# Fourth attention: softmax weights multiply the context first, keys stay plain fp32

**Profiler page.** The page is one execution under the profiler, slowest core; times in us unless marked ns, Lnnn a source line. Parts: engine busy times, 40 slices in busy tenths (PEclk is TensorE's granted clock), DMA queues, the critical chain, the costliest instruction groups (busy, mean ns, idle before and its releaser), DMA issues.

```text
span 566.5 us, 10048 instructions; the slowest of 8 cores (552.0 to 566.5 us)
## 1 busy us (share of the span) xinstructions
PE 473.6 (84%) x3800; PEld 348.3 (61%) x3831; DVE 380.7 (67%) x752; ACT 305.4 (54%) x626; POOL 232.9 (41%) x268
## 2 busy tenths in 40 slices
PE   2999789987669994888888886969898989968996
PEld 1554668866458452466666664447656869958885
DVE  4456487668585975799999992839643236327996
ACT  3466336534424532799999997346654256324441
POOL 2301246622302000466666665487754310034771
PEclk9999899999668885588889997779999989998999
DMA  7992000009400008930000000000062030000000
GB/s 191 281 315 50 1 1 1 1 14 304 151 1 1 1 0 244 334 100 3 2 2 2 3 3 1 1 0 1 2 221 93 1 135 34 2 1 0 1 1 20
DMA packets 7944, 35.71 MB, mean 63 GB/s; under 512 B 2557, under 2 KB 3877, under 8 KB 6104
## 3 DMA queue, kind: packets, MB, share of 16 engines
q1 hardware_dynamic: 7896, 35.06, 20.2%
HBM read 34.79 MB, written 0.26 MB: 62 GB/s over the span
## 4 chain that ended last, share of the span: by engine, by line
PE 53%; DVE 23%; issue 10%; ACT 8%; POOL 4%; DMA 2%; SPq 1%; DVEq 0%; POOLq 0%
PE ps L376 8%; DVE arena_a L1520 4%; PE ps L1095 3%; PE ps L1369 3%; ACT arena_a L1582 3%; PE ps L1106 3%; DVE arena_c_r L564 3%; PE ps L2247 3%; PE ps L2254 2%; PE ps L2209 2%; PE ps L1635 2%; PE ps L1292 2%; PE ps L1990 2%; PE ps L660 2%; DMA ctxT<-in_ctxT 2%
## 5 line engine op out<-in xcount | busy, mean ns | idle before, releaser
L1520 DVE TENSOR_SCALAR_CACHE_REDUCE arena_a<-ps,arena_c 128x1024 bf16<-128x1024 f32 x64 | 83.9, 1310 | 6.8 <-PE ps L1626 4.0
L454 POOL TENSOR_TENSOR arena_c_r<-arena_a,arena_c_r 128x512 fp32r<-128x512 f32 x33 | 43.0, 1305 | 108.1 <-ACT arena_c_r L444 107.5
L1582 ACT ACTIVATE arena_a<-ps,arena_c 128x1024 f32<-128x1024 f32 x64 | 76.4, 1194 | 3.0 <-DVE arena_a L1520 3.0
L376 PE MATMUL ps<-arena_c_r 128*128 128x256 f32 (+1 forms) x378 | 68.3, 322 | 0.9 <-DVE arena_c_r L564 0.9
L376 PEld LDWEIGHTS ps<-arena_c_r 128*128 128x128 f32 x378 | 53.5, 200 | 6.0 <-DVE arena_c_r L564 1.1
L1635 PE MATMUL ps<-ident_hf,arena_a 128*128 128x128 f16 x512 | 42.5, 231 | 16.0 <-ACT arena_c L1484 9.5
L1635 PEld LDWEIGHTS ps<-ident_hf,arena_a 128*128 128x128 f16 x512 | 32.4, 103 | 35.1 <-POOL arena_a L1470 25.4
L1626 PE MATMUL ps<-arena_c 128*128 128x512 bf16 x98 | 36.7, 437 | 4.9 <-ACT arena_c L1554 2.7
L1470 POOL TENSOR_SCALAR arena_a<-arena_a,arena_c 128x1024 f32<-128x1024 f32 x32 | 35.8, 1119 | 3.1
L1470 POOL TENSOR_SCALAR arena_a<-arena_a 128x1024 f32<-128x1024 f32 x32 | 33.5, 1046 | 2.5
L1647 PEld LDWEIGHTS ps<-arena_c 128*128 128x128 f16 x512 | 28.7, 96 | 5.0 <-issue 3.5
(11 more groups left out here) (335 smaller groups left out, 1137.9 us busy)
## 6 DMA issues: line engine op xcount, KB each, us to landing
arena_a<-in_m_wa SPq DMA_DIRECT2D x1, 2176.0 KB, 9.4
arena_a<-in_m_wb SPq DMA_DIRECT2D x1, 2176.0 KB, 16.0
arena_b<-in_m_w SPq DMA_DIRECT2D x1, 2176.0 KB, 9.3
ctxT<-in_ctxT SPq DMA_DIRECT2D x2, 1024.0 KB, 12.4
arena_a<-in_m_wa SPq DMA_DIRECT2D x1, 2048.0 KB, 12.9
arena_a<-in_m_wb SPq DMA_DIRECT2D x1, 2048.0 KB, 19.8
arena_a<-in_m_w SPq DMA_DIRECT2D x1, 2048.0 KB, 24.8
arena_a<-in_ctx SPq DMA_DIRECT2D x1, 2048.0 KB, 9.8
```

The source lines that it names most:

```text
L376: m = nc.tensor.matmul(to, a, b, start=start and n == 0, stop=stop and n == 2, **kw)
L454: nc.gpsimd.tensor_tensor(w_l[:, b % DEEP], wab[:, :, :, b * P:(b + 1) * P], w_h[:, b % DEEP], ALU.subtract).then_inc(rests, 1)
L1520: nc.vector.tensor_scalar(scaled, score(i, half), nsq[:, j, h:h + 1], start, ALU.mult, ALU.min, accum_out=bias[:, i % 2, half:half + 1]).t ...
L1582: nc.scalar.activation(part(n, half, ex), score(n, half), ACT.Exp, scale=sq[:, j, h:h + 1], bias=bias[:, n % 2, half:half + 1], accum_out= ...
```

**Starting point.**

| | before |
|---|---|
| median of 3 runs | 575.95 us (573.65 to 579.65) |
| profiled execution's own time | 568.27 us |
| its span on the slowest core | 566.5 us |
| TensorE matmul busy in the span | 473.6 us (84%) |
| VectorE busy | 380.7 us (67%) |
| ScalarE busy | 305.4 us (54%) |
| GpSimd busy | 232.9 us (41%) |
| windows of core 6: quantised FFN | 355.2 to 414.4 us |
| first query projection, first scores, last result | 431.0, 455.9, 503.4 us |

**Reference program.**

```python
...
# context: 16 tiles of 128 rows x 256; 16 query heads, 4 key/value heads, head size 128
q = (hidden_states @ Wq).reshape(B, S, N_HEADS, HEAD_DIM)
k = (encoder_hidden_states @ Wk).reshape(B, S_enc, N_KV_HEADS, HEAD_DIM)
v = (encoder_hidden_states @ Wv).reshape(B, S_enc, N_KV_HEADS, HEAD_DIM)
q = rms_norm(q, q_norm_w)
k = rms_norm(k, k_norm_w)
k = jnp.repeat(k, groups, axis=2)
v = jnp.repeat(v, groups, axis=2)
scores = jnp.einsum('bqhd,bkhd->bhqk', q, k) * scale
probs = jax.nn.softmax(scores, axis=-1)
out = jnp.einsum('bhqk,bkhd->bqhd', probs, v)
out = out.reshape(B, S, N_HEADS * HEAD_DIM)
return out @ Wo
...
x = x + _L2_ffn_ref(...)    # quantised FFN, the layer before
x = x + _L3_xattn_ref(_layernorm(x, axis=-1), ctx_2048, L3_xattn_Wq, ...)
x = x + _L3_ffn_ref(...)
```

**Patch.** The parts in fp32r go, with their rounding and their rests; all keys are plain fp32 matmuls into two banks, and VectorE scales them straight out of PSUM into one of three buffers. No values are projected from the context. Softmax weights multiply the untransposed context (loaded as `a3_ctx`), 256 columns for two batches and two halves of the width, and after each four groups the value weights multiply that product, 512 columns at a time; ScalarE and VectorE share the copies. Keys 14 and 15 are made after queries 0 and 2. Some steps of the quantised FFN move to later key tiles. The diff, cut to its core:

```diff
-                eng.wait_ge(on, 1)
-                weights3_rest(eng)
-                context3_rest(eng, FIRST3)
...
-                weights3_round(eng, (pv, N))
+                eng.wait_ge(pv, N)
                 scratch = A[:, A_WORDS - 1280:A_WORDS - 256].bitcast(F16)
                 sizes_scalar(0, scratch)
-                context3_round(eng, FIRST3)
-                eng.wait_ge(atr, 1)
+                eng.wait_ge(tt, HALVES * N + 1)
                 nc.scalar.activation(aT, ps[:, 0, :].rearrange("p (k t) -> p k t", k=KB), ACT.Copy).then_inc(acp, 1)
...
-                      3: [(gate_value, 0)], 4: [(hidden, 0), (ternary, 2, 0)], 5: [(quantised, 0), (ternary, 2, 1)],
-                      6: [(ternary, 2, 2), (gate_value, 1)], 7: [(hidden, 1), (quantised, 1)], 10: [(result, 0), (result, 1)]}
+                      3: [(gate_value, 0)], 4: [(hidden, 0)], 5: [(ternary, 2, 0), (quantised, 0)], 6: [(ternary, 2, 1)],
+                      7: [(ternary, 2, 2), (gate_value, 1)], 8: [(hidden, 1)], 9: [(quantised, 1)], 10: [(result, 0), (result, 1)]}
...
-        a3_wk, a3_wv, a3_wq, a3_wo = W3([KB, G3 * P]), W3([KB, G3 * P]), W3([KB, H3 * P]), W3([H3, D])
-        a3_in = load(4, sem("a3_weights"), (a3_wk, d["a3_wk"]), (a3_wv, d["a3_wv"]), (a3_wq, d["a3_wq"]), (a3_wo, d["a3_wo"]))
+        a3_wk, a3_wq = W3([KB, G3 * P]), W3([KB, H3 * P])
+        W3.at[0] = 6144
+        a3_wo = W3([H3, D])
+        a3_wv = ctxT[:, 0, 0:KB * G3 * P].rearrange("p (k e) -> p k e", k=KB)
+        a3_in = load(4, sem("a3_weights"), (a3_wk, d["a3_wk"]), (a3_wq, d["a3_wq"]), (a3_wo, d["a3_wo"]))
         K3 = carve(C, 0, C_WORDS)
-        a3_kT, a3_val = K3([G3, CT]), K3([CTILES, G3 * P])
+        a3_kT = K3([G3, CT])
+        a3_ctx, a3_mix = K3([CTILES, D]), K3([KB * G3, PER, H3 // G3 * ROWS])
+        a3_ctx_in = load(5, sem("a3_context"), (a3_ctx, d["ctx"]))
+        load(6.25, a3_ctx_in[0], (a3_wv, d["a3_wv"]))
+        a3_wv_in = a3_ctx_in[0], 2 * a3_ctx_in[1]
...
+        NAT3 = 3
+        early3 = a3_mix.rearrange("p a b c -> p (a b c)")[:, 0:(2 + NAT3) * G3 * P].rearrange("p (n g e) -> p n g e", n=2 + NAT3, g=G3)
+        k_sq, k_nat = early3[:, 0:2], early3[:, 2:2 + NAT3]
...
-        def weights3_round(eng, products_done):
-
-            eng.wait_ge(*a3_in)
-            nc.scalar.activation(wk_h, groups3(a3_wk), ACT.Copy).then_inc(rounded3, 1)
-            eng.wait_ge(*products_done)
-            nc.scalar.activation(wv_h, groups3(a3_wv), ACT.Copy).then_inc(rounded3, 1)
-
-        def weights3_rest(eng):
-            eng.wait_ge(rounded3, ROUNDED3 + 1)
-            nc.gpsimd.tensor_tensor(wk_l, groups3(a3_wk), wk_h, ALU.subtract).then_inc(rests3, 1)
-            eng.wait_ge(rounded3, ROUNDED3 + 2)
-            for kb in range(KB):
-                last = nc.gpsimd.tensor_tensor(wv_l[kb], groups3(a3_wv)[:, kb], wv_h[:, kb], ALU.subtract)
-            last.then_inc(rests3, 1)
-
-        def context3_round(eng, b):
-            if FIRST3 <= b <= LAST3:
-
-                after(eng, v3m, b - SLOTS3 + 1 if b - SLOTS3 >= FIRST3 else 0)
-                nc.scalar.activation(x3_h[b % SLOTS3], ctxT[:, :, columns3(b)], ACT.Copy).then_inc(rounded3, 1)
-
-        def context3_rest(eng, b):
-            if FIRST3 <= b <= LAST3:
-                eng.wait_ge(rounded3, ROUNDED3 + parts3_step(b))
-                nc.gpsimd.tensor_tensor(ctxT_r[:, :, columns3(b)], ctxT[:, :, columns3(b)], x3_h[b % SLOTS3], ALU.subtract).then_inc(rests3, 1)
-
-        def project3(to, b, w, w_high, w_low):
-
-            if FIRST3 <= b <= LAST3:
-                nc.tensor.wait_ge(rests3, RESTS3 + parts3_step(b))
-            for kb in range(KB):
-                if FIRST3 <= b <= LAST3:
-                    m = three(to.rearrange("p (g e) -> p g e", g=G3), (x3_h[b % SLOTS3][:, kb, :], ctxT_r[:, kb, columns3(b)]), (w_high[:, kb], w_low[kb]),
-                              kb == 0, kb == KB - 1)
-                else:
-                    m = nc.tensor.matmul(to, ctxT[:, kb, columns3(b)], w[:, kb, :], start=kb == 0, stop=kb == KB - 1)
-            return m
...
+                m = nc.tensor.transpose(ps[:, KT3B, g * P:(g + 1) * P], k_nat[:, b % NAT3, g, :], ident[:])
...
-            if b == CTILES - LATE + 1:
-
-                pe.wait_ge(v3_cp, CTILES - LATE)
-            else:
-                after(pe, k3_read, b - 1 if b == CTILES - LATE + 2 else b)
-            m = project3(ps[:, keys3_bank(b), :], b, a3_wk, wk_h, [wk_l[:, kb] for kb in range(KB)])
+            after(pe, k3_n, b - 1)
+            for kb in range(KB):
+                m = nc.tensor.matmul(ps[:, b % 2, :], ctxT[:, kb, b * P:(b + 1) * P], a3_wk[:, kb, :], start=kb == 0, stop=kb == KB - 1)
             m.then_inc(k3m, 1)
-            if b < CTILES - LATE:
-                values3_tensor(b, V3B)
-            if b:
-                keys3_turn(b - 1)
-
-
-        LATE = 3
-
-        def values3_tensor(b, bank):
-            after(nc.tensor, v3_cp, b)
-            m = project3(ps[:, bank, :], b, a3_wv, wv_h, wv_l)
-            m.then_inc(v3m, 1)
-
-        def values3_scalar(ss, b, bank):
-            ss.eng.wait_ge(v3m, b + 1)
-            nc.scalar.activation(a3_val[:, b, :], ps[:, bank, :], ACT.Copy).then_inc(v3_cp, 1)
+            if b >= 2:
+                keys3_turn(b - 2)
...
-            got = ps[:, keys3_bank(b), :].rearrange("p (g e) -> p g e", g=G3)
+            got = ps[:, b % 2, :].rearrange("p (g e) -> p g e", g=G3)
             eng.wait_ge(k3m, b + 1)
             after(eng, k3_ss, b - 1)
             nc.scalar.activation(k_sq[:, b % 2, :, :], got, ACT.Square).then_inc(k3_sq, 1)
-            after(eng, k3_tn, b - 1)
-            nc.scalar.activation(k_nat[:, b % 2, :, :], got, ACT.Copy).then_inc(k3_read, 1)
-            if b < CTILES - LATE:
-                values3_scalar(ss, b, V3B)
-            if b:
-                keys3_copy(ss, b - 1)
+            if b >= 2:
+                keys3_copy(ss, b - 2)
+
+        def keys3_scaled(vs, b):
+            vs.eng.wait_ge(k3_rs, b + 1)
+            after(vs.eng, k3_tn, b - NAT3 + 1)
+            nc.vector.tensor_tensor(k_nat[:, b % NAT3, :, :], ps[:, b % 2, :].rearrange("p (g e) -> p g e", g=G3),
+                                    k_rs[:, b, :].unsqueeze(2).broadcast_to([P, G3, P]), ALU.mult).then_inc(k3_n, 1)
...
+            if b:
+                keys3_scaled(vs, b - 1)
...
-            eng.wait_ge(k3_rs, b + 1)
-            eng.wait_ge(k3_read, b + 1)
-            nc.gpsimd.tensor_tensor(k_nat[:, b % 2, :, :], k_nat[:, b % 2, :, :], k_rs[:, b, :].unsqueeze(2).broadcast_to([P, G3, P]), ALU.mult
-                                    ).then_inc(k3_n, 1)
-
-
-        KEYS3_BETWEEN, LN3_AFTER = 11, 13
+
+
+        KEYS3_BETWEEN, LN3_AFTER, FIRST_QUERIES = 11, 13, 14
+        KEY_AFTER_QUERY = {0: 14, 2: 15}
+        LAST_TURNS = {4: 14, 6: 15}
...
+            def mixed(u, b):
+                return (a3_mix[:, :, (2 * u + b) % PER, :], ps[:, MIX + b, :].rearrange("p (k c) -> p k c", k=KB * G))
+
+            def value(t, g):
+                return (oT[:, g * R:(g + 1) * R, t * PER:(t + 1) * PER, :].rearrange("p r b s -> p b r s"),
+                        ps[:, VAL + g % 2, :].rearrange("p (b r s) -> p b r s", b=PER, r=R))
...
+                def odd_values(t):
+                    for g in (1, 3):
+                        eng.wait_ge(vm, G * t + g + 1)
+                        to, got = value(t, g)
+                        nc.vector.tensor_copy(to, got).then_inc(oc[1], 1)
+
+                def added(t):
+                    eng.wait_ge(rm, t + 1)
+                    return nc.vector.tensor_tensor(x_res[:, t, :], x_res[:, t, :], ps[:, OUT + t, 0:D], ALU.add)
...
+                    if i == PER_TILE + 3:
+                        odd_values(0)
+                    if i >= 3:
+                        eng.wait_ge(mm, 2 * (i - 3) + 2)
+                        to, got = mixed(i - 3, 1)
+                        nc.vector.tensor_copy(to, got).then_inc(mc, 1)
+                added(0)
+                odd_values(1)
+                added(1).then_inc(x_done, 1)
 
...
+                def even_values(t):
+                    for g in (0, 2):
+                        eng.wait_ge(vm, G * t + g + 1)
+                        to, got = value(t, g)
+                        nc.scalar.activation(to, got, ACT.Copy).then_inc(oc[0], 1)
...
-                        eng.wait_ge(om, n + 1)
-                        nc.scalar.activation(oT[:, :, 2 * n:2 * n + 2, :].rearrange("p h b s -> p b h s"),
-                                             ps[:, PV + n % 2, :].rearrange("p (b h s) -> p b h s", b=2, h=H), ACT.Copy).then_inc(oc, 1)
+                    if i == PER_TILE + 3:
+                        even_values(0)
+                    if i >= 3:
+                        eng.wait_ge(mm, 2 * (i - 3) + 1)
+                        to, got = mixed(i - 3, 0)
+                        nc.scalar.activation(to, got, ACT.Copy).then_inc(mc, 1)
+                even_values(1)
```

(133 more changed lines are left out.)

20 lines of the change are left out of this document (2 added, 18 removed).

**Forecast.** VectorE quantises the FFN with TensorE working in its gaps; afterwards TensorE bounds everything. 576 - 7 - 4 + 13.8 - 1 + 1 = 579, less 1 for bubbles: 578 us, range 569 to 586.

**Outcome.** Slower: a run takes 1.6% more time than it did.

The changed kernel takes 580.5 us (median of 10 runs, 576.8 at the least); the kernel before, timed again beside it, 575.6 us. In some executions of either kernel the cores of one die or of both run at a lower granted clock and take some per cent longer; both medians hold such executions, the ratio leaves them out and so is not the quotient of the two. It is 1.0163, 95% interval 1.0095 to 1.0230: 5 to 13 us more, about 9.4 us at the point. The profiled execution took 581.19 us.

What follows compares the result with a forecast made beforehand.

Steps and rivals of the forecast that it cites:

- slower by over 1%: Whole kernel: the outcome of a time more than 1% above the kernel before; chance 0.38.
- within 1%: Whole kernel: the outcome of a time no more than 1% from the kernel before; chance 0.37.
- 11 us ahead of the first score: Before the attention's scores: expected gain, 7 us in the FFN and 4 us from its end to the first score.
- The FFN 7 us shorter: Sixth, quantised FFN: ends about 7 us sooner through less contention, less VectorE idling and a start 1 us earlier.
- VectorE's 15 us of waiting: Quantised FFN: VectorE idles some 15 us altogether, of which 3 to 4 us were expected to stay.
- 7.6 us of scalings: Quantised FFN: 11 key scalings moved onto VectorE at 0.69 us each add 7.6 us there.
- From the FFN's end to the first score 4 us less: Last keys and queries: this stage shrinks from 41.4 us to about 37.5, so 4 us more gain.
- The value projection, 13.8 us on TensorE: Attention, behind the product: 16 matmuls of 512 columns at 0.865 us add 13.8 us where TensorE bounds.
- 1 us for bubbles that the values fill: Taken off the sum of 579 us: 1 us of bubbles that the value projection fills.
- the product itself would take as long as before, 1.73 us: Attention loop: the product's 4 matmuls of 256 columns take 1.73 us, as much as its 8 small ones before.
- The microsecond ahead of the FFN: Before the quantised FFN: 1 us gained because ScalarE's rounding there goes.
- One microsecond for the copies: Attention: another 0.69 us VectorE copy per group stays just under TensorE's 3.35 us; a microsecond may slip.

**Why the prediction came near in time and missed in its terms.**

The forecast was 578 us, two more than before; measured were 580.5 us and a ratio of 1.0163. The direction and the range held, the range in part by its width. The chance for slower by over 1% was put at 0.38, level with "within 1%", because the sum came out too small by some 7 us: three of its terms were off the same way.

The measured loss has two parts. The value projection, moved behind the product with the softmax weights, puts 14 us of matmuls where TensorE bounds; that was reckoned with. What was to pay for it, 11 us ahead of the first score, came only to 4.0 us (99.55 to 95.55, from the end of the third attention, medians of the cores), and the main cause of that is the place of the key scaling on VectorE. It was issued behind the sums of the next key tile, and it frees the PSUM bank that TensorE needs for the tile after, so that projection, squares, sums and scaling ran in a ring with the FFN's steps in between; TensorE waited 17.3 us for it. Exchanging the two instructions, nothing else, brought the gain ahead of the first score to 9.95 us (89.60) and the ratio to the kernel before from 1.0163 to 1.0012. Scaling on GpSimd from a copy of ScalarE brought 0.9977, and with the keys' three fp32r matmuls put back besides, 0.9927, with a gain of 12.15 us (87.40). With the scaling left on VectorE behind the sums, those three matmuls changed nothing (1.0162). The moved steps of the quantised FFN were never put back, so what they are worth is not known.

**The FFN 7 us shorter: the step that failed.** It was reckoned that projecting keys alone would let TensorE run ahead, that VectorE's 15 us of waiting would fall to 3 or 4, and that 7.6 us of scalings would fill the rest. The FFN became 2.05 us shorter (57.75 to 55.70, median of the cores; 3.9 us on the slowest core of each profile). A scaling was sized rightly, 0.68 us; the waiting was not. On those cores VectorE's named waits fell from 15.5 to 8.8 us and its whole idle time from 18.0 to 11.3. Its busy time grew by 3.0 us only, as its other work took some 4 us less, so without that the FFN would hardly have become shorter at all. The order in which VectorE holds its instructions, and what each one frees, was in the diff and was not followed round. With the exchange the FFN took 50.80 us, 6.95 us shorter than before. That this is the 7 us of the forecast is in part luck, as VectorE still idled 6.7 us of it. Taking the scaling's time off VectorE altogether made it no shorter (51.30 us), so in the FFN its load was not the cost.

**From the FFN's end to the first score 4 us less.** It was 1.95 us less, 41.80 to 39.85. Queries did start sooner, after 11.9 instead of 16.8 us, but with two key projections and their transposes among them they took 27.95 us to the first score instead of 25.00. Of TensorE's 17.3 us of waiting for the scaling 3.8 us lie here. The exchange brought queries only to 11.0 us after the FFN's end, scaling on GpSimd to 7.5. In that run a copy by ScalarE frees the bank, ahead of sums and scaling, and VectorE has less work too; which of the two does it was not separated.

**The value projection, 13.8 us on TensorE: right.** Its blocks took 7.19 and 6.87 us. With half of their matmuls left out the attention was 4.95 us shorter; the second block gave back its whole half (6.87 to 3.63 us), in the first a wait of 1.7 us for a copy came to light, which the full block had hidden. That agrees with the forecast's 1 us for bubbles that the values fill. That the product itself would take as long as before, 1.73 us, was right in the loop's middle.

**The microsecond ahead of the FFN: not seen, and counted twice.** A start 1 us earlier, from ScalarE's rounding being gone, stood in the 7 us and again in the sum as a term of its own. The last result of the third attention starts at 350.2 us at the median of the cores before and at 351.3 in the changed kernel, with the cores of each 7 to 10 us apart, so a gain of 1 us can't be seen.

**One microsecond for the copies: too small.** The attention grew by 17.65 us, 3.6 us beyond the two blocks. A product waits for both copies of the one before as it has but one pair of banks; a second pair of banks gave back 2.45 us of it. The forecast set VectorE's load against TensorE's period, 3.35 us a group, and found room. What counts at the loop's start and end, where no scores fill the gap, is the latency of product, copy, product: 1.98 and 0.70 and 0.14 us in the chain.

**The measured 9.4 us against the traces' 13.6.** The metric is the slowest core. In the timed executions behind the ratios, the median of all cores' spans was 559.5 us in the kernel before and the median of the slowest 567.6, 8 us apart; on a second chip these were 563.8 and 570.4. In the changed kernel they were 572.6 and 577.7, in executions apart from these. So a typical core lost 9 to 13 us and the slowest one 7 to 10, on either chip more on the typical core. The same holds for the repairs. With the exchange a typical core took 567.4 us against 563.8 before on the same chip, with scaling on GpSimd 564.1 against 559.5, and with the three fp32r matmuls besides 564.2 against 563.8: level or faster on the slowest core, not yet on a typical one. And the exchange is worth 8.7 us by the ratios and 4.7 by the stages. On cores with a granted clock of 0.91 or more the changed kernel took 570.9 us at the median and the exchange 567.3, and on cores below 0.905 it was 575.4 against 570.6 (only six core spans with the exchange), so by this too the ring's share is 4 to 5 us. The slowest core was at the lower of these clocks in 11 of 12 timed executions of the changed kernel and in 3 of 8 with the exchange. Why that is so, and why the cores of the kernel before lie so far apart, was not tried.

**What to carry to other kernels.**

When an operation moves to another engine, draw the loop of who frees what for whom, in that engine's order of issue: a short instruction that frees a buffer belongs ahead of the one that waits for the next tile, and two neighbouring instructions exchanged were worth 1.5% of the slowest core's time here, 4.7 us by the stages, while their load of 0.7 us each was worth nothing in the FFN. Work moved from beside a busy engine to a stage that its own engine bounds costs its full length or nearly, so what it frees upstream must be shown, wait by wait, to be freed. And a single buffer that is enough by the sums of load may still cost at a loop's start and end, where nothing else covers the copy.

**What the hardware showed unexpectedly.**

- The cores of one execution can lie far apart although all run the same program: the kernel before had spans from 552.0 to 566.5 us at granted clocks from 0.944 to 0.896 in its profiled execution, while the kernel with the exchanged scaling had 564.3 to 570.3 us at 0.922 to 0.934. In timed executions the first and the last core lay 12.1 and 13.5 us apart in the kernel before (two chips, medians) and 5.9 with the exchange. A kernel can be slower on its typical core and level in the metric: with the exchange, 567.4 us as the median of all cores against 563.8 before, and 570.4 against 570.4 for the slowest.
- A short wait can cost twice. After 1.81 us without a matmul the next key projection ran for the most part at the granted clock's lower level (0.62 over 397.5 to 402.0 us) and took 3.48 us where its neighbours took 2.0. The Trainium skill, "TensorE: Matmul & The Clock Gate", section "What's actually happening", has it that the throttled clock is the default and activity lifts it; the rows agree with a clock that had fallen around the waits, though a neighbouring wait of 1.64 us was not followed by a lower clock, so the wait's length alone does not tell.
- VectorE's FFN operations of 2,048 columns took 1.95 to 2.06 us in three of nine cases in the kernel before, in which GpSimd has its rests and scalings beside them, and 1.22 to 1.29 us in all nine in the changed one, in which GpSimd is busy 23.0 us in the FFN and not 41.2. With the scaling on GpSimd again (busy 36.6 us) three of the nine took 1.34 to 1.53 us, and with the keys' rests there besides (42.3 us) four took 1.34 to 1.63. So they are slower where GpSimd has more to do, though not by as much as before; which of its operations does it was not tried.
